# Block lists of a routed MLP: input rows turned two slots ahead, another order on ScalarE and VectorE, rows of 128 words

### What does this kernel compute?

```python
def _L0_ffn_ref(x, Wg, bg, W1, b1, W2, b2, gamma, beta):   # D 128, H 512, E 8
    logits = jnp.einsum('btd,de->bte', x, Wg) + bg
    top2_vals, top2_idx = jax.lax.top_k(logits, 2)
    scores = jax.nn.softmax(top2_vals, axis=-1)
    onehot = jax.nn.one_hot(top2_idx, E, dtype=x.dtype)
    combine = jnp.einsum('btk,btke->bte', scores, onehot)
    h = jnp.einsum('btd,edh->bteh', x, W1) + b1[None, None]
    h = jax.nn.gelu(h, approximate=False)
    y = jnp.einsum('bteh,ehd->bted', h, W2) + b2[None, None]
    out = jnp.einsum('bted,bte->btd', y, combine)
    return _layer_norm(x + out, gamma, beta)

x = x + 0.5 * _L0_ffn_ref(_layernorm(x, axis=-1), ...)
x = x + _L0_attn_ref(_layernorm(x, axis=-1), ...)
x = x + 0.5 * _L0_ffn_ref(_layernorm(x, axis=-1), ...)
```

### What was edited?

Rows in DRAM become 128 words long instead of 129: the token's index takes the place of the constant one (column 127), and the one is written once into partition 127 of the turned rows. There are two copies of the turned rows' high and low parts in SBUF; the PSUM bank that they are turned into stays a single one. TensorE turns the rows of slot s + 2, not of s + 1, behind `up` of slot s. ScalarE rounds the turned gelu right behind the gelu, then the rows of slot s + 2, then makes the mask. VectorE takes the low part of the rows last in a slot, behind `y_out`. Around the slot where the second part of a list begins (`EARLY`), the rows of two slots are turned in one.

```diff
-ROW = D + 1
+ROW = D
+def rows_in(phase, s):
+    early = EARLY[phase]
+    if s == early - 2:
+        return ()
+    rows = (early, early + 1) if s == early - 1 else (s + 2,)
+    return tuple(i for i in rows if i < SLOTS)
...
-        bx = sb("bx", [P, 2, P], F32R)
-        bx_hi, bx_lo = bx[:, 0, :], bx[:, 1, :]
+        bx = sb("bx", [P, 2, 2, P], F32R)
+        bx_hi, bx_lo = bx[:, 0, :, :], bx[:, 1, :, :]
...   # TensorE, blocks
+                        turn_rows(n0 + 1)
...
                     if s < SLOTS:
                         up(n0 + s, experts[s])
-                    if s + 1 < SLOTS:
-                        turn_rows(n0 + s + 1)
+                    for i in rows_in(phase, s)[0:1]:
+                        turn_rows(n0 + i)
...
                     if s >= 2:
                         down(n0 + s - 2, experts[s - 2])
+                    for i in rows_in(phase, s)[1:2]:
+                        turn_rows(n0 + i)
...   # ScalarE
             def rows_high(n):
                 act.wait_ge(bx_filled, n + 1)
-                if n >= 1:
-                    act.wait_ge(h_filled, n)
-                act.activation(bx_hi, ps[:, X_BANK, 0:P], ACT.Copy).then_inc(bx_hi_done, 1)
+                if n >= 2:
+                    act.wait_ge(h_filled, n - 1)
+                act.activation(bx_hi[0:P - 1, n % 2, :], ps[0:P - 1, X_BANK, 0:P], ACT.Copy).then_inc(bx_hi_done, 1)
...
                         gelu(n0 + s)
-                    if s + 1 < SLOTS:
+                    if s + 1 == EARLY[phase]:
                         rows_high(n0 + s + 1)
-                        pick(n0 + s + 1)
                     if s >= 1:
                         g_high(n0 + s - 1)
+                    for i in rows_in(phase, s)[-1:]:
+                        rows_high(n0 + i)
+                    if s + 1 < SLOTS:
+                        pick(n0 + s + 1)
...   # VectorE
                 rows_low(n0)
+                rows_low(n0 + 1)
                 for s in range(SLOTS + 2):
-                    if s + 1 < SLOTS:
+                    if s + 1 == EARLY[phase]:
                         rows_low(n0 + s + 1)
                     if 1 <= s <= SLOTS:
                         g_low(n0 + s - 1)
                     if s >= 2:
                         y_out(n0 + s - 2)
+                    for i in rows_in(phase, s)[-1:]:
+                        rows_low(n0 + i)
```

More of the change, by code:

```diff
@@ L53 @@
 FRONT = GT - 1
-CONSTS_SET = 12
+CONSTS_SET = 13
 SCHED_STEPS = (23, 20, 23, 19)
@@ L488, in second_ids @@
                     gp.wait_ge(scattered[(q - 3) % PAIRS], 16 * 4 * ((q - 3) // PAIRS + 1))
-                gp.tensor_copy(rows2[:, q % 3, :, D:D + 1].bitcast(U32),
+                gp.tensor_copy(rows2[:, q % 3, :, D - 1:D].bitcast(U32),
                                ids_sb[:, 1, 2 * r:2 * r + 2].unsqueeze(2)).then_inc(ids_set, 1)
@@ L521, in scatter_y @@
                 gp.indirect_dma_start(
-                    expert_y, bass.IndirectOffsetOnAxis(ap=x_row(n, slice(D, D + 1)).bitcast(U32), axis=0),
+                    expert_y, bass.IndirectOffsetOnAxis(ap=x_row(n, slice(D - 1, D)).bitcast(U32), axis=0),
                     y_rows[:, n % YB, :], None).then_inc(y_scattered[n % YB], 16)
@@ L599, in _ @@
             gp.memset(order[:, 0, 0:EXPERTS], 0.0).then_inc(consts_set, 1)
-            gp.memset(rows1[:, :, D:D + 1], 1.0).then_inc(consts_set, 1)
+            gp.memset(bx_hi.bitcast(F32), 1.0).then_inc(consts_set, 1)
+            gp.memset(bx_lo.bitcast(F32), 0.0).then_inc(consts_set, 1)
             gp.memset(shift.bitcast(F32), 0.0).then_inc(shift_zeroed, 1)
@@ L765, in up @@
                 lo = w1_lo[:, bass.ds(e, 1), :].rearrange("p a n -> p (a n)")
-                pe.matmul(o, bx_hi, hi, start=True, stop=False)
-                pe.matmul(o, bx_hi, lo, start=False, stop=False)
-                pe.matmul(o, bx_lo, hi, start=False, stop=True).then_inc(h_filled, 1)
+                pe.matmul(o, bx_hi[:, n % 2, :], hi, start=True, stop=False)
+                pe.matmul(o, bx_hi[:, n % 2, :], lo, start=False, stop=False)
+                pe.matmul(o, bx_lo[:, n % 2, :], hi, start=False, stop=True).then_inc(h_filled, 1)
             def turn_g(n):
@@ L825, in blocks @@
                         pe.wait_ge(b1_moved, 16 * 2 * EXPERTS)
+                    if s == 0 and phase == 1:
+                        turn_rows(n0 + 1)
                     if s < SLOTS:
                         up(n0 + s, experts[s])
-                    if s + 1 < SLOTS:
-                        turn_rows(n0 + s + 1)
+                    for i in rows_in(phase, s)[0:1]:
+                        turn_rows(n0 + i)
                     if phase == 1:
@@ L1194, in second_rows @@
                 act.wait_ge(ids_set, q + 2)
-                act.activation(rows2[:, q % 3, :, 0:D], rows1[:, 2 * r:2 * r + 2, 1:1 + D], ACT.Copy)\
+                act.activation(rows2[:, q % 3, :, 0:D - 1], rows1[:, 2 * r:2 * r + 2, 1:D], ACT.Copy)\
                     .then_inc(rows2_done, 1)
@@ L1260, in blocks @@
                     rows_high(n0)
+                    rows_high(n0 + 1)
                     pick(n0)
+                else:
+                    rows_high(n0 + 1)
                 for s in range(SLOTS + 1):
@@ L1717, in rows_low @@
                 vec.wait_ge(bx_hi_done, n + 1)
-                vec.tensor_tensor(bx_lo, ps[:, X_BANK, 0:P], bx_hi.bitcast(F32), ALU.subtract)\
+                if n >= 2:
+                    vec.wait_ge(h_filled, n - 1)
+                vec.tensor_tensor(bx_lo[0:P - 1, n % 2, :], ps[0:P - 1, X_BANK, 0:P],
+                                  bx_hi[0:P - 1, n % 2, :].bitcast(F32), ALU.subtract)\
                     .then_inc(bx_lo_done, 1)
@@ L2057, in shape_constants @@
     fill = np.zeros((SROWS, ROW), np.uint32)
-    fill[:, D] = PICKS * TOKENS + np.arange(SROWS)
+    fill[:, D - 1] = PICKS * TOKENS + np.arange(SROWS)
     rank_mats = np.zeros((P, P + EXPERTS + P), np.float32)
```

### What does the profiler show before the change?

How to read it: one execution, slowest core, us unless ns; L and a number is a source line. 1 busy time by engine, 2 the same in 40 slices (tenths; PEclk the granted TensorE clock), 3 DMA queues, 4 the chain that set the end, 5 groups by cost and what they waited for, 6 DMA issues and landing times. The chain is left out here.

```text
span 507.3 us, 10269 instructions
## 1 busy us (share of the span) xinstructions
PE 415.5 (82%) x3166; PEld 328.2 (65%) x3166; DVE 355.0 (70%) x1149; ACT 256.9 (51%) x518; POOL 210.2 (41%) x269
## 2 busy tenths in 40 slices
PE   5856757999899998989888889987977789999910
PEld 3532556888698876666566656655566678888710
DVE  4778243555977778899999999783355555558856
ACT  1423234866466644666566565754634356665500
POOL 4373743675454321120223343142136457545431
PEclk9766778999999995999999999999879789999965
DMA  9610721113111018940000000001111111132231
GB/s 289 240 43 23 217 60 48 48 53 97 51 48 38 23 58 270 328 156 23 5 27 3 23 12 13 12 22 33 33 31 54 42 44 58 53 96 69 88 110 42
DMA packets 33203, 37.81 MB, mean 75 GB/s; under 512 B 5504, under 2 KB 28032, under 8 KB 32752
## 3 DMA queue, kind: packets, MB, share of 16 engines
q1 hardware_dynamic: 28144, 27.36, 18.0%
q0 software_dynamic: 4544, 9.35, 5.4%
q10 hardware_dynamic: 464, 0.44, 0.4%
HBM read 26.71 MB, written 20.36 MB: 93 GB/s over the span
## 5 line engine op out<-in xcount | busy, mean ns | idle before, releaser
L1247 ACT ACTIVATE stage<-ps 128x512 f32<-128x512 f32 x78 | 46.6, 598 | 84.1 <-PE ps L768 74.2
L1724 DVE TENSOR_TENSOR ring_hi<-ps,ring_hi 128x512 fp32r<-128x512 f32 x78 | 53.8, 690 | 44.4 <-ACT ring_hi L1254 31.5
L1838 DVE TENSOR_REDUCE mx<-ps 128x4 f32<-128x1024 f32 x64 | 77.3, 1214 | 7.4 <-PE ps L888 7.3
L793 PE MATMUL ps<-w_hl,ring_hi 128*128 x234 | 67.8, 358 | 15.5 <-issue 8.6
L1302 ACT ACTIVATE stage<-ps 128x1024 f32<-128x1024 f32 x64 | 65.5, 1024 | 28.2 <-PE ps L899 27.3
L502 POOL DMA_INDIRECT sorted_x<-rows,place_at x32 | 32.3, 1010 | 75.9 <-DVE place_at L1542 56.3
L794 PE MATMUL ps<-w_hl,ring_hi 128*128 x312 | 62.2, 241 | 0.0
L793 PEld LDWEIGHTS ps<-w_hl,ring_hi 128*128 128x128 f32 x234 | 45.9, 196 | 22.0 <-issue 20.9
L521 POOL DMA_INDIRECT expert_y<-stage,arena x39 | 38.7, 993 | 51.3 <-DVE stage L1732 46.4
L521 POOL DMA_INDIRECT expert_y<-stage x39 | 39.0, 1000 | 49.5 <-DVE stage L1732 47.7
L794 PEld LDWEIGHTS ps<-w_hl,ring_hi 128*128 128x128 f32 x312 | 56.2, 199 | 0.0
(11 more groups left out here) (204 smaller groups left out, 1024.7 us busy)
## 6 DMA issues: line engine op xcount, KB each, us to landing
sorted_x<-fill SPq DMA_DIRECT2D x8, 1096.5 KB, 17.7
stage<-w SPq DMA_DIRECT2D x16, 256.0 KB, 6.2
y_got<-expert_y SPq DMA_DIRECT2D x24, 128.0 KB, 2.3
stage<-sorted_x SPq DMA_DIRECT2D x39, 64.5 KB
arena<-sorted_x SPq DMA_DIRECT2D x39, 64.5 KB
x_tok<-x SPq DMA_DIRECT2D x4, 256.0 KB, 5.2
sorted_x<-rows,place_at POOLq DMA_INDIRECT x64
stage<-sel SPq DMA_DIRECT2D x1, 1024.0 KB
```

The source lines that it names most:

```text
L793: pe.matmul(both, bg_hi[:, s, c, :], w, start=(c == 0), stop=False, skip_group_check=True)
L1247: act.activation(g_full[:, s, :], ps[:, H_BANK, :], ACT.Gelu).then_inc(g_done, 1)
L1724: vec.tensor_tensor(bg_lo[:, s, :, :].rearrange("p c n -> p (c n)"), ps[:, g_bank(n), :], bg_hi[:, s, :, :].rearrange("p c n -> p (c n)"). ...
L1838: vec.tensor_reduce(mx[:, t, :].rearrange("p (r g j) -> p r j g", r=2, g=2)[:, pair, 2 * jp:2 * jp + 2, :], ps[:, at:at + 2, :].rearrange( ...
```

### How long did it take before?

| | |
|---|---|
| median of 3 runs | 510.9 us (510.44 to 511.3) |
| the profiled execution's own time | 509.08 us |
| its span | 507.3 us |
| busy: TensorE / VectorE / ScalarE / GpSimd | 415.5 / 355.0 / 256.9 / 210.2 us |
| mean granted TensorE clock | 0.905 of full speed |

### Faster or slower?

New time over old: 1.0282, so slower.

| | before | after |
|---|---|---|
| median of 10 runs | 510.67 us (508.3 to 514.17) | 527.94 us (521.86 to 533.05) |
| ratio | | 1.0282, 95% interval 1.023 to 1.0334 |
| the profiled execution's own time | 509.08 us | 525.86 us |
| its span | 507.3 us | 524.0 us |
| busy TensorE / VectorE / ScalarE | 415.5 / 355.0 / 256.9 us | 425.2 / 351.0 / 263.7 us |

The kernel became slower by 2.8%, some 14 us. The ratio leaves disturbed runs out, which is why it is smaller than that of the medians.

The account below looks back on a forecast made before the run. TensorE sets the pace in the block lists, with a new wait for the single bank of turned rows. 510.9 + 11.5 (longer slots) - 2 (turning two ahead) gives about 520 us, range 508 to 529.

Parts of the forecast that it names:

- the single PSUM bank for the turned rows: In block-list slots, VectorE reads it last, behind y_out; TensorE stalls about 0.35 us, a slot becomes about 2.70 us.
- The forecast's chain: From down's end to the next turn of rows: y_out 0.41, rows' low part 0.29, TensorE's answer 0.25 us.
- 50 slots at 0.23 us each: Of 78 slots, about 50 run at TensorE's pace and each lengthens by 0.23 us: 11.5 us more.
- the saving of 2 us from turning two slots ahead: In slots where rows come late, turning them two slots ahead should save about 2 us.
- The stall of `down` behind `y_out`: About every second slot, down's first load sat idle 0.23 us; earlier rounding of the turned gelu takes this away.
- TensorE's own order: In the block lists TensorE sets the pace: up to up takes 2.35 us with no stall.
- The row format: Shorter rows save almost nothing, as their transfers lie ahead of their use.

### Why was the prediction right in direction and in range, and what in its sum was not?

The forecast was 520 us and slower with a chance of 0.75; measured was a ratio of 1.0282, which on the median before of 510.67 us is 525 us.

**The main cause is the single PSUM bank for the turned rows.** The forecast said that VectorE now reads it last in a slot, behind the output sum (`y_out`), so that TensorE waits before it can turn (transpose) the next rows. That is what the trace shows: in the 33 slots that follow one another evenly (the even slots below) TensorE is idle for about 0.3 us ahead of the turn, and a slot takes 2.79 us where it took 2.49 to 2.52. That is 9.4 us, of the 16.7 us between the two profiled spans. With a second bank, all else as changed, such a slot took 2.34 us.

The Trainium skill, page "Perfetto Trace Analysis", section "Optimization Strategy", says that the same gap repeating on the engine that should be saturated can mean too few buffers in SBUF or PSUM. By that rule, the trace agrees: the gap of 0.3 us recurs in each of these slots, and a second bank took it away.

**What holds the bank was named only in part.** The forecast's chain began at the last matmul of `down` (the multiplication by W2): then `y_out`, the low part of the rows, and TensorE's answer. In the changed kernel's trace `down` had ended 0.24 us before `y_out` began. The rows of the kernel before showed this already: `down` ended at 116.96 and `y_out` began at 117.33, when VectorE was at the end of the gelu's low part:

```profile
116.72 0.69 DVE L1724 TENSOR_TENSOR ring_hi<-ps,ring_hi 128x512 fp32r<-128x512 f32 x1 [0.48 <-ACT ring_hi L1254]
```

What came last in the changed kernel was again the low part of the turned gelu, since TensorE turns the gelu only after the rows that wait for the bank. So the wait feeds itself: rows turned, gelu turned, its high part, its low part, `y_out`, low part of the rows, rows turned, 2.79 us in all. Two exchanges of neighbours show it. With the low part of the rows ahead of `y_out`, the link of 0.33 us went and the slot fell by 0.33, to 2.46 us. With the gelu turned ahead of the rows the loop was open, a slot took 2.42 us and the kernel was level with the one before (1.0034, interval 0.9978 to 1.009).

**The terms of the sum.** The forecast took 50 slots at 0.23 us each, 11.5 us. Measured were 33 slots at 0.29 us, 9.4 us: the slots in which attention is prepared (46.7 us against 46.6 for fifteen of them) have other limits and did not become longer, and the first ones of each list hardly did (0.9 and 0.5 us). Too many slots at too small a loss each came near the right product by luck.

**The step that failed is the saving of 2 us from turning two slots ahead.** It was a cost. At the start of the first list the turn waited 2.3 us for its rows instead of 3.5, but the rows of one slot near the end are queued behind a load of routed outputs that waits for VectorE. Turned one slot ahead they came in time; turned two ahead they stopped TensorE for 1.96 us, and the last three slots took 10.5 us instead of 7.7, a loss of 2.9 us. With the loads of two slots queued one place earlier the three slots took 7.8 us. With two banks and the late loads the last three took 12.3 us, and the kernel stayed at 1.0214 of before; with two banks and the earlier loads they took 6.9 us and it fell to 0.9942 (0.9903 to 0.9982).

**What the forecast left out is the granted clock.** It acted in two places. Behind the stop of 1.96 us near the end it was 0.63, and with two banks, behind a stop of 2.32 us, it was 0.50 and 0.55 for two slots, so the last three slots took 12.3 us. With the gelu turned ahead of the rows the same stop (1.91 us) left the clock at 1.00, and the three slots took 9.1 us. So what a late load costs is its wait and, in some of the traces, a lower clock behind it.

The profiled execution spent 4.1 us more in attention, where nothing was changed, with the granted clock at 0.85 and 0.93 in two stretches of 25 us where it had been 0.95 and 1.00. A kernel with the same lists, but for the queue order of two loads, spent 188.1 us there, as before (188.6). So these 4.1 us are no fixed part of the change. Over all eight traces attention's time goes with its granted clock: 187.0 and 187.1 us at 0.96, 188.1 to 188.6 at 0.95, 190.2 and 190.4 at 0.94, 192.7 at 0.93. From run to run the changed kernel's mean clock went from 0.887 to 0.902, and its time with it, from about 529 to 522 us. With the two loads queued earlier its clock (0.898 to 0.905 in four runs) was that of the kernel before beside it (0.892 to 0.909), and the ratio was still 1.0278, so the changed kernel is slower without a lower clock too.

**What was right beside it.** The stall of `down` behind `y_out`, about 0.23 us in every second slot before, did go: in the even slots the changed kernel's trace has no such wait. Without the bank's wait that gain shows: 2.34 us a slot, the 2.35 that TensorE's own order was said to need. The row format was put at almost nothing, and alone it measured 1.0011 (0.9958 to 1.0064).

The experiment with two banks used a bank of its own, not another part of the same one. The Trainium skill, page "PSUM — Partial Sum Buffer", section "PSUM bank collisions raise a hardware error", asks for accesses of different engines to be ordered by bank and quadrant, not by address. No run here shows that.

**What remains open** is a cost of some us in the kernels that turn rows two slots ahead. With the late loads mended and one bank the ratio was 1.0218 or more, 11 us, where the even and last slots account for 9.4. With two banks alone it was 1.011 or more, where the even and last slots would make it level. With both mended they would give 1.3% less than before, and the ratio was 0.6% less, at most 1.0%. A part may lie in the first slots of the lists: the first list's slot 11 began at 95.1 to 98.7 us in the six traces of such kernels, at 91.5 and 96.8 in the two others. With one trace of each kernel that is not shown.

### What carries over to other kernels?

When work is moved further ahead, look at every buffer on the way for one that has no second copy. Here the two SBUF copies were given and the PSUM bank ahead of them was not, and the wait moved to it. A second bank removed the wait, and so did moving the waiting operation behind one that need not wait (2.34 and 2.42 us a slot). When an operation is moved to the end of an engine's slot, follow its result round the other engines until it comes back: the sum of the starts along that loop is the slot's least length, and one exchange of neighbours on any engine in it shows whether the loop is real. When a consumer moves one slot earlier, look through the queue of loads for every wait that stands ahead of its data, above all at the end of a list, where other loads are mixed in.

### What did the runs show of the hardware?

TensorE's start behind a VectorE result took different times. In the kernel before, the weight load of `down` began 0.25 us after `y_out` had ended (115.40 to 115.65), and 0.24 or 0.25 us after it in ten more of the thirteen such waits in the even slots. In the changed kernel the turn of the rows began 0.15 us after the low part of the rows had ended (117.30 to 117.45), and 0.14 or 0.15 us after it in each of the 33 even slots. The forecast used 0.25 for both. Why they differ is not shown.

A stop of TensorE of about 2 us can lower the clock of the matmuls behind it, and need not. The granted clock of the stretch behind it was 0.63 after 1.96 us, 0.50 after 2.32 us, and 1.00 after 1.91 us, each in one trace.
